# Two-layer graph network on one core: two of the four gate tiles move behind pair 4, the means shrink to two products, the ring of weights grows to ten

## The chip, the cores and the metric

The kernel runs on one core of a Trainium2 chip. Its engines work in parallel, each through its own list of instructions in order, and wait for one another on semaphores: TensorE (PE in the profile), VectorE (DVE), ScalarE (ACT), GpSimd (POOL) and SyncE (SP), whose queue issues most transfers. The metric is device time in microseconds (us) of one execution; lower is better.

## The reference, cut to what matters

```
h  = relu(layernorm(x));  x = x + graph_layer(h, adj)      # 16 batches, N = 512, D = 384
h  = relu(layernorm(x));  x = x + dense_attention(h, adj)

graph_layer: 12 heads of 32
  hw = h @ W;  th = tanh(hw)
  attn = th@w_src + (th@w_dst)^T;  leaky_relu;  -999 where no edge;  softmax
  out  = elu(attn @ hw + b)
  gate = sigmoid(h @ H_w.T + H_b)
  return gate * out + (1 - gate) * h
```

A node without any edge gets a uniform softmax, so its row is the mean of `hw` over the nodes. The kernel forms that mean apart, as (column sums of h)/N times W.

## The kernel before, in words

The program has a graph phase and a dense phase; the change lies in the first and at the seam. The graph phase is a sequence of slots (`graph_slots`). In slot b the engines attend over batch b (`att`), while the *front* of batch b+1 (`f`) is prepared and the tail of batch b-1 is finished. A slot has six steps, one for each pair of heads (`PAIRS`). Every engine runs an order written out by hand (the lists `front_before`, `front_after` on PE and ACT, `front` on DVE, and `lead` for work that belongs to the next phase).

For one pair, DVE writes eight tiles of unnormalised attention weights (`probabilities`: `g_prob`, 128x512 float32, a ring of 8), PE multiplies each of them with the features (two passes each, 16 matmul records into `g_ps_o`), ACT copies the result (`oT`), PE transposes it (`turn`, into `g_ps_t`), ACT copies it to `g_raw` (`turned`).

The front of a batch is this chain: DVE `front_norm` (statistics), POOL `front_norm` (the power, `g_rstd`), DVE `front_shift`, ACT `front_norm` (writes `g_h`), PE `front_transpose` (12 transposes, after pair 0), ACT and DVE `front_transposed` (high and low parts), PE `front_h` (36 products, behind pair 1), ACT tanh, PE `front_thT` and `front_adjT` (behind pair 2), PE `front_rows` (behind pair 3), DVE `front_rows` (maxima, minima and a clip, between pair 3 and pair 4), ACT `front_rows` (writes the exponentials `g_g_row` and `g_qb_rows`), PE `front_qbT` (behind pair 5), ACT `front_qb` (writes `g_qb`). SP stores `g_g_row` and spreads it over 128 partitions (`store_g`, `spread_g`: the operand `g_g_all` of the next slot's weights, two transfers of that front, then two more). With `g_qb` the next slot can begin: DVE `front_h2` scales the features, then writes the weights of pair 0.

At the head of slot b PE also makes the gate products of batch b (four tiles, 10 matmuls of 384 columns each: `gates`, with tile 1 of batch 0 in a bank of its own), the last `turn` of batch b-1, and the mean of batch b (`mean`, nine matmuls of 384 columns whose stationary operand repeats one column 128 times). For that ACT and DVE write `g_cs_hi` and `g_cs_lo` (128x384) in every front.

Three banks of PSUM take all results of the front in a fixed cycle (`front_uses`); a new use waits until the one three places before has been read.

In the last graph slot (att = 15) there is no front. `lead` fills it with the first steps of the dense phase for its batch 0: `first_transpose`, `first_qk`, and their copies on ACT and DVE (`first_transposed_hi`/`_lo`, `first_qk_hi`/`_lo`), all in the same step of the slot as on PE, and the weights' low parts (`weight_lo`). After it DVE finishes batch 15 (`finish`), SP stores it, and the dense phase begins: POOL makes the mask and adds the rest of batch 1 (`add_guest`), SP then stores x1 and loads the parts of batch 2, which POOL (`gather`) and ACT (`lone_share`) need. DVE and ACT open the dense phase with a wait for the store of batch 15's `g_raw`.

## Time and profile before

| | |
|---|---|
| median of 3 runs | 1842.83 us (1841.79 to 1845.67) |
| profiled execution | 1842.63 us, its span 1840.8 us |
| clock of TensorE granted, mean over the span | 0.994 of full speed |
| graph phase | from 0 to about 836 us of the span |
| dense phase | from there to the end |

Busy time on PE counts matmuls whose ends are modelled. Times in the rows count from the start of the span. A row of the timeline gives start, duration, engine, line of the kernel, operation, tile written and tile read, how many instructions, and in brackets the idle time ahead of it with what ended it.

### The profile page before, as it was taken

What the parts mean: (1) busy time and instruction counts of PE and PEld (TensorE: products, weight loads), DVE (VectorE), ACT (ScalarE), POOL (GpSimd) and SP (SyncE); (2) the same over time, 40 slices, a digit from 0 to 9 for tenths busy, and PEclk for the clock granted to TensorE, in tenths of its full rate; (3) what the DMA queues carried; (4) which work ended last, traced back from release to release, by engine and by line L of the source; (5) the groups of instructions that cost most, each with busy time, mean ns of one, the idle gap of its engine ahead of it and who ended that gap; (6) DMA issues with size and microseconds to landing.
All of it is one profiled execution on the core that took longest, in us unless ns stands there. A gap on an engine that the chain in (4) does not pass through costs nothing.

```text
span 1840.8 us, 30358 instructions
## 1 busy us (share of the span) xinstructions
PE 1761.6 (96%) x9360; PEld 1174.5 (64%) x9360; DVE 1500.6 (82%) x2973; ACT 1129.7 (61%) x2552; POOL 528.1 (29%) x558
## 2 busy tenths in 40 slices
PE   6999999999999999977999999999999999999999
PEld 4555555555555555535677777777777777777776
DVE  4888899999899898876787878878787888788765
ACT  5555655555554555526767766766776677667664
POOL 0000011111111011005445634553455445445110
PEclk9999999999999999998999999999999999999999
DMA  4343533344353344323432452355234424442221
GB/s 136 130 140 122 184 143 145 145 144 162 125 193 115 138 144 145 139 98 113 149 92 86 156 164 77 102 154 162 59 122 154 144 64 137 154 137 66 85 75 58
DMA packets 112323, 232.83 MB, mean 126 GB/s; under 512 B 13138, under 2 KB 75108, under 8 KB 112164
## 3 DMA queue, kind: packets, MB, share of 16 engines
q1 hardware_dynamic: 93444, 205.31, 32.4%
q10 hardware_dynamic: 18720, 25.58, 5.4%
q8 instruction: 77, 1.26, 0.3%
q14 instruction: 82, 0.67, 0.1%
HBM read 154.32 MB, written 63.95 MB: 119 GB/s over the span
## 4 chain that ended last, share of the span: by engine, by line
PE 83%; DVE 5%; issue 5%; ACT 4%; DMA 1%; POOL 1%; ACTq 0%; SPq 0%; DVEq 0%; POOLq 0%
PE g_ps_o L1111 18%; PE a_ps_f L1685 15%; PE g_ps_f L992 10%; PE a_ps_p L1739 9%; PE a_ps_o L1752 9%; PE a_ps_s L1728 4%; PE a_ps_s L1729 4%; PE a_ps_m L1685 4%; DVE g_prob L1246 3%; PE g_ps_t L1082 3%; PE g_ps_f L1061 2%; PE g_ps_f L1000 1%; ACT g_thT L867 1%; ACT g_h L834 1%; PE a_ps_m L1692 1%
## 5 line engine op out<-in xcount | busy, mean ns | idle before, releaser
L1246 DVE SCALAR_TENSOR_TENSOR g_prob<-g_g_all,g_qb,g_adjT 128x512 f32<-128x512 f32 x768 | 537.3, 769 | 60.4 <-PE g_ps_o L1111 58.7
L1622 ACT ACTIVATE a_prob<-a_prob,a_neg_max 128x512 f32<-128x512 f32 x384 | 274.5, 716 | 230.5 <-DVE a_neg_max L1843 228.0
L1111 PE MATMUL g_ps_o<-g_prob,g_h 128*33 128x512 f32 x1536 | 377.4, 601 | 8.7 <-DVE g_prob L1246 8.7
L1843 DVE CUSTOM_DVE_ANT_0 a_prob<-a_ps_s,a_mask 128x512 f32<-128x512 f32 x384 | 249.2, 685 | 74.5 <-PE a_ps_s L1729 72.5
L1739 PEld LDWEIGHTS a_ps_p<-a_ident,a_prob 128*128 128x128 f32 x1536 | 171.8, 141 | 109.6 <-issue 50.3
L1111 PEld LDWEIGHTS g_ps_o<-g_prob,g_h 128*33 128x33 f32 x1536 | 88.0, 111 | 238.9 <-issue 155.4
L1739 PE MATMUL a_ps_p<-a_ident,a_prob 128*128 128x128 f32 x1536 | 208.2, 277 | 14.8 <-DVE a_probT L1851 12.3
L769 POOL TENSOR_TENSOR g_rstd<-g_mv,a_minus_half 128x4 f32<-128x4 f32 x16 | 19.2, 1203 | 623.5 <-DVE g_mv L1166 616.0
L1851 DVE COPY a_probT<-a_ps_p 128x512 f32<-128x512 f32 x192 | 132.1, 688 | 77.1 <-PE a_ps_p L1739 75.3
L1752 PE MATMUL a_ps_o<-a_probT,a_v 128*64 128x512 f32 x768 | 187.2, 606 | 0.4 <-DVE a_context L1868 0.4
L1728 PE MATMUL a_ps_s<-a_half,a_half 128*128 128x512 f32 x384 | 156.7, 408 | 5.3 <-DVE a_neg_max L1843 2.8
L914 ACT ACTIVATE g_raw<-g_ps_t 128x256 f32<-128x256 f32 x96 | 36.9, 384 | 200.4 <-PE g_ps_t L1082 200.0
L1729 PE MATMUL a_ps_s<-a_half,a_half 128*128 128x512 f32 x384 | 151.2, 394 | 0.0
L268 POOL TENSOR_TENSOR a_raw<-a_raw,a_gate 128x384 f32<-128x384 f32 x64 | 68.4, 1068 | 216.6 <-DVE a_raw L328 216.6
L1628 ACT ACTIVATE a_probT<-a_ps_p 128x512 f32<-128x512 f32 x192 | 112.5, 586 | 28.0 <-PE a_ps_p L1739 27.1
L402 DVE SCALAR_TENSOR_TENSOR a_half<-a_ps_f,a_b_cols,a_half 64x512 fp32r<-64x512 f32 x130 | 97.4, 750 | 14.9 <-ACT a_half L390 11.4
L1752 PEld LDWEIGHTS a_ps_o<-a_probT,a_v 128*64 128x64 f32 x768 | 47.6, 136 | 89.4 <-issue 87.6
L390 ACT ACTIVATE a_half<-a_ps_f,a_b_cols 64x512 fp32r<-64x512 f32 x130 | 88.4, 680 | 4.7 <-PE a_ps_f L431 2.4
L260 POOL TENSOR_TENSOR a_raw<-a_raw,a_guest 128x384 f32<-128x384 f32 x64 | 62.2, 971 | 98.2 <-ACT a_guest L293 95.5
L254 POOL TENSOR_TENSOR a_raw<-a_raw 128x384 f32<-128x384 f32 x64 | 58.2, 909 | 99.2 <-DMA a_raw<-raw_scratch 99.2
L1082 PEld LDWEIGHTS g_ps_t<-a_ident,g_oT 128*128 128x128 f32 x384 | 41.3, 140 | 68.8 <-issue 67.0
L1728 PEld LDWEIGHTS a_ps_s<-a_half,a_half 128*128 128x128 f32 x384 | 72.7, 189 | 17.2 <-DVE a_neg_max L1843 4.0
(196 smaller groups left out, 3911.3 us busy)
## 6 DMA issues: line engine op xcount, KB each, us to landing
g_g_all<-g_rows_scratch SPq DMA_DIRECT2D x96, 512.0 KB, 5.8
raw_scratch<-g_raw SPq DMA_DIRECT2D x16, 794.0 KB, 3.4
a_raw<-raw_scratch SPq DMA_DIRECT2D x16, 794.0 KB, 6.0
g_xin<-x SPq DMA_DIRECT2D x16, 768.0 KB, 6.2
h_scratch<-g_h SPq DMA_DIRECT2D x16, 768.0 KB, 3.5
gate_scratch<-g_gate SPq DMA_DIRECT2D x16, 768.0 KB, 5.7
a_gate<-gate_scratch SPq DMA_DIRECT2D x16, 768.0 KB, 8.1
a_h<-h_scratch SPq DMA_DIRECT2D x16, 768.0 KB, 9.5
```

The lines of the kernel that those rows point to most:

```text
L992: mm = pe.matmul(out, lhs, rhs, start=n == 0, stop=n == len(terms) - 1)
L1111: pe.matmul(ps_o[pr % 2][64 * a:64 * a + GE + 1, :], h2[att.parity][:, m, h], prob[:, n % 8], start=m == 0, stop=m == NT - 1).then_inc(pro ...
L1246: dve.scalar_tensor_tensor(out=prob[:, n % 8], in0=g_all[:, g_slot(b, pr) + a], scalar=qb[p][:, m, h:h + 1], in1=adjT[p][:, m], op0=ALU.ma ...
L1622: act.activation(tile, tile, ACT.Exp, bias=neg_max[:, h, t:t + 1], scale=-1.0, accum_out=den[:, h, t:t + 1]).then_inc(exp_done.sem, 1)
L1628: act.activation(probT[:, 2 * (n % 2)], ps_p[0][:, :], ACT.Copy).then_inc(probT_act.sem, 1)
L1685: mm = pe.matmul(out, lhs, rhs, start=n == 0, stop=n == len(terms) - 1)
L1728: pe.matmul(ps_s[a][:, :], q, le.k_twice[at][a][:, :], start=True, stop=False)
L1729: pe.matmul(ps_s[a][:, :], q, le.k_rest[at][a][:, :], start=False, stop=True).then_inc(score_ready.sem, 1)
L1739: mm = pe.transpose(ps_p[a][:, t * P:(t + 1) * P], prob[:, prob_slot(b, g, t, a), m * P:(m + 1) * P], ident[:, :])
L1752: pe.matmul(ps_o[64 * a:64 * a + AE, :], v[b.parity][:, m, AE * h:AE * (h + 1)], probT[:, 2 * (n % 2) + a], start=m == 0, stop=m == NT - 1 ...
L1843: dve.tensor_tensor_reduce(out=prob[:, prob_slot(b, g, t, a)], in0=ps_s[a][:, :], in1=mask[b.parity][:, t], scale=-1.0 / AE ** 0.5, scalar ...
L1851: dve.tensor_copy(probT[:, 2 * (n % 2) + 1], ps_p[1][:, :]).then_inc(probT_dve.sem, 1)
```

## The change

Six edits come together.

1. Gate tiles 0 and 1 of the front's batch are made in the slot before, behind pair 4 (PE `gates(f, 0, 1)` behind the turn of pair 3, ACT `gates` behind the copy of pair 4); tiles 2 and 3 stay at the head of the next slot.
2. The mean is made twice in all instead of 16 times: `MEANS` has batches 0 and 1, and batches 2 to 15. The column sums of all batches are kept (`colsum`), ACT and DVE split them in `split_sums` (at the end of slots 0 and 14), PE multiplies in slots 1 and 15, and SP stores 2 and 14 rows at once.
3. The ring of `g_prob` has ten tiles instead of eight. The space comes from `hb32` and the smaller `cs_hi`, `cs_lo`.
4. DVE `front_rows` moves from between pairs 3 and 4 into the middle of pair 5, and ACT `front_rows` from step 4 to step 5, behind the two gate tiles.
5. In the last slot one of three transposes moves a step later on PE and ACT, the products of queries and keys too, and DVE's part of each is a step behind that of PE. `double_keys` moves from step 4 to 5.
6. DVE and ACT open the dense phase with waits for the stores of gates and means instead of that for the raw store of batch 15; POOL's wait goes, and DVE waits for the raw store only ahead of the first writes of `c_lo`.

```diff
+PROBS = 10
+MEANS = ((0, 2), (2, NBATCH))
+FIRST_TRANSPOSE_AT = {1: (0, 1), 2: (2,)}
...
             + [(("rows", 0), (clip_done, 1), (qbrow_done, 2))]
+            + [(("z", t), (tanh_done, t + 1)) for t in (0, 1)]
             + [(("qbT", 0), (qb_done, 1))]
-            + [(("z", t), (tanh_done, t + 1)) for t in range(NT)]
-            + [(("hm", 0), (hm_done, 1))]
+            + [(("z", t), (tanh_done, t + 1)) for t in (2, 3)]
+            + [(("gap", 0), (qb_done, 1))]
...
+            def split_sums(i):
+                first, last = MEANS[i]
+                act.wait_ge(hi_done.sem, hi_done.done(Batch(0, last - 1), KT))
+                if i > 0:
+                    act.wait_ge(hm_ready, i)
+                act.activation(cs_hi[:, :, 0:last - first], colsum[:, :, first:last], ACT.Identity, scale=1.0 / N
+                               ).then_inc(cshi_done, 1)
...
-            front_before = [[(front_norm,)], [], [(front_h, 3), (front_colsum,)], [], [(front_rows,)], []]
+            front_before = [[(front_norm,)], [], [(front_h, 3)], [], [], [(front_rows,)]]
             front_after = [[(front_transposed,)], [(front_h, 0, 1), (front_cast,), (front_h, 2)],
-                           [(front_thT,), (front_adjT,)], [], [], [(front_qb,)]]
+                           [(front_thT,), (front_adjT,)], [], [(gates, 0, 1)], [(front_qb,)]]
             def lead(at, pr):
+                if (at, pr) in ((0, 5), (LAST - 1, 5)):
+                    split_sums(0 if at == 0 else 1)
...
-            front_after = [[], [(front_h, 2, 3)], [(front_adjT,)], [], [], []]
+            front_after = [[], [(front_h, 2, 3)], [(front_adjT,)], [], [(gates, 0, 1)], []]
...
                 if att is not None:
-                    gates(att, *(range(2, NT) if att.index == 0 else range(NT)))
+                    gates(att, 2, 3)
...
-                if att is not None:
-                    mean(att)
+                if att is not None and att.index in (1, LAST):
+                    mean(0 if att.index == 1 else 1)
...
-                        dve.wait_ge(prob_used.sem, prob_used.done(b, n - 7))
+                        dve.wait_ge(prob_used.sem, prob_used.done(b, n - PROBS + 1))
...
-                     [[], [], [], [front_colsum]], [[], [], [front_rows], []], [[], [], [], []]]
+                     [[], [], [], [front_lone]], [[], [], [], []], [[], [front_rows], [], []]]
             def lead(at, pr):
+                if (at, pr) in ((0, 5), (LAST - 1, 5)):
+                    split_sums(0 if at == 0 else 1)
...
-                if at == LAST and pr in (2, 3):
-                    first_qk_lo(dve, le, pr - 2)
+                if at == LAST and pr in (4, 5):
+                    first_qk_lo(dve, le, pr - 4)
...
-            dve.wait_ge(stored.raw_out.sem(END), stored.raw_out.done(END))
+            dve.wait_ge(stored.gate_out.sem, stored.gate_out.done(END, 16))
+            dve.wait_ge(stored.hmean_out, 32)
```

On PE the place is the end of a slot. `g_ps_o` rows are the products of a pair, `g_ps_t` its turn, `g_qb_rows` the transposes of `front_qbT`, and `g_hw` rows belong to the gates. Before, from the rows' product (behind pair 3) to the first gate product of the next slot:

```order
L1061 MATMUL g_ps_f<-g_thT,g_wsd 128x512 x3
L1111 MATMUL g_ps_o<-g_prob,g_h_0 33x512 x8
L1082 MATMUL g_ps_t<-a_ident,g_oT 128x128 x4
L1111 MATMUL g_ps_o<-g_prob,g_h_0 33x512 x8
L1082 MATMUL g_ps_t<-a_ident,g_oT 128x128 x4
L1068 MATMUL g_ps_f<-a_ident,g_qb_rows 128x128 x4
L992 MATMUL g_ps_f<-g_hw_hi,g_hT_hi 128x384
```

Of the change the same place from the last products of gate tile 1 on:

```order
L1005 MATMUL g_ps_f<-g_hw_hi,g_hT_lo 128x384
L1005 MATMUL g_ps_f<-g_hb_rows,g_ones_r 128x384
L1123 MATMUL g_ps_o<-g_prob,g_h_0 33x512 x8
L1097 MATMUL g_ps_t<-a_ident,g_oT 128x128 x4
L1083 MATMUL g_ps_f<-a_ident,g_qb_rows 128x128 x4
L1005 MATMUL g_ps_f<-g_hw_hi,g_hT_hi 128x384
```

Twenty gate products now stand between pair 4 and pair 5, that is ahead of the transposes of `g_qb_rows`; before, all forty stood behind them.

On ACT the same place, before (`g_oT` is the copy of a pair, `g_raw` rows are `turned`):

```order
L966 ACTIVATE g_oT<-g_ps_o 128x512
L896 ACTIVATE g_g_row<-g_s_clip,g_ext 12x512
L899 ACTIVATE g_qb_rows<-g_ps_f,g_ext 12x512
L901 ACTIVATE g_qb_rows<-g_ps_f,g_ext 12x512
L914 ACTIVATE g_raw<-g_ps_t 128x4x64
L917 ACTIVATE g_raw<-g_ps_t 128x4x2
L966 ACTIVATE g_oT<-g_ps_o 128x512
```

and of the change:

```order
L979 ACTIVATE g_oT<-g_ps_o 128x512
L880 ACTIVATE g_gate<-g_ps_f 128x384
L883 ACTIVATE g_gate<-g_gate 128x384
L880 ACTIVATE g_gate<-g_ps_f 128x384
L883 ACTIVATE g_gate<-g_gate 128x384
L905 ACTIVATE g_g_row<-g_s_clip,g_ext 12x512
L908 ACTIVATE g_qb_rows<-g_ps_f,g_ext 12x512
L910 ACTIVATE g_qb_rows<-g_ps_f,g_ext 12x512
L923 ACTIVATE g_raw<-g_ps_t 128x4x64
```

The row that the next slot's `g_g_all` comes from now stands behind the copy of pair 4 and behind both gate tiles, so behind PE's twenty gate products.

On DVE the place is the last graph slot, steps 1 to 5, before:

```order
L317 TENSOR_TENSOR a_w_lo_54<-a_stage_58,a_w_hi_50 128x1152
L373 TENSOR_TENSOR a_hT_lo<-a_ps_f,a_hT_hi 128x512 x3
L1246 SCALAR_TENSOR_TENSOR g_prob<-g_g_all,g_qb,g_adjT 128x512 x8
L402 SCALAR_TENSOR_TENSOR a_half_62<-a_ps_f,a_b_cols,a_half_62 64x512
L402 SCALAR_TENSOR_TENSOR a_half_63<-a_ps_f,a_b_cols,a_half_63 64x512
L1246 SCALAR_TENSOR_TENSOR g_prob<-g_g_all,g_qb,g_adjT 128x512 x8
L402 SCALAR_TENSOR_TENSOR a_half_68<-a_ps_f,a_b_cols,a_half_64 64x512
```

and of the change:

```order
L320 TENSOR_TENSOR a_w_lo_54<-a_stage_58,a_w_hi_50 128x1152
L1258 SCALAR_TENSOR_TENSOR g_prob<-g_g_all,g_qb,g_adjT 128x512 x8
L376 TENSOR_TENSOR a_hT_lo<-a_ps_f,a_hT_hi 128x512 x2
L1258 SCALAR_TENSOR_TENSOR g_prob<-g_g_all,g_qb,g_adjT 128x512 x8
L376 TENSOR_TENSOR a_hT_lo<-a_ps_f,a_hT_hi 128x512
L1258 SCALAR_TENSOR_TENSOR g_prob<-g_g_all,g_qb,g_adjT 128x512 x8
L405 SCALAR_TENSOR_TENSOR a_half_62<-a_ps_f,a_b_cols,a_half_62 64x512
```

Every piece that waits for PE and ACT (`a_hT_lo`, `a_half`) now has one more pair's weights ahead of it.

## Rows read from the trace of the kernel before

**Rows 1.** Page, busy time and share of the span of each engine
```profile
PE 1761.6 (96%) x9360; PEld 1174.5 (64%) x9360; DVE 1500.6 (82%) x2973; ACT 1129.7 (61%) x2552; POOL 528.1 (29%) x558
```

**Rows 2.** Timeline of PE, from slot 8's head to its end
```profile
429.57 0.42 PE L992 MATMUL g_ps_f<-g_hw_hi,g_hT_hi 128*128 128x384 f32 x1
...
436.97 0.42 PE L992 MATMUL g_ps_f<-g_w_hi,g_cs_hi 128*128 128x384 f32 x1
...
438.74 3.63 PE L1111 MATMUL g_ps_o<-g_prob,g_h 128*33 128x512 f32 x16
...
444.12 3.63 PE L1111 MATMUL g_ps_o<-g_prob,g_h 128*33 128x512 f32 x16
...
468.77 3.63 PE L1111 MATMUL g_ps_o<-g_prob,g_h 128*33 128x512 f32 x16
...
472.92 5.01 PE L1111 MATMUL g_ps_o<-g_prob,g_h 128*33 128x512 f32 x16
477.86 0.66 PE L1082 MATMUL g_ps_t<-a_ident,g_oT 128*128 128x128 f32 x4
```

**Rows 3.** Timeline of DVE, the same slot
```profile
430.67 1.76 DVE L1227 TENSOR_TENSOR g_h<-g_hs,g_qb 128x1536 f32<-128x1536 f32 x1 [0.59 <-ACT g_qb L909]
...
433.11 7.21 DVE L1246 SCALAR_TENSOR_TENSOR g_prob<-g_g_all,g_qb,g_adjT 128x512 f32<-128x512 f32 x8
440.25 0.15 DVE L1172 SCALAR_TENSOR_TENSOR g_shift<-g_mv,g_rstd 128x4 f32<-128x4 f32 x1
...
471.46 5.37 DVE L1246 SCALAR_TENSOR_TENSOR g_prob<-g_g_all,g_qb,g_adjT 128x512 f32<-128x512 f32 x8
...
479.04 0.17 DVE L1166 TENSOR_SCALAR g_mv<-g_mv 128x4 f32<-128x4 f32 x1
```

**Rows 4.** Timeline of ACT, the same slot
```profile
430.23 0.34 ACT L909 ACTIVATE g_qb<-g_ps_f 128x176 f32<-128x176 f32 x1
...
471.71 0.72 ACT L896 ACTIVATE g_g_row<-g_s_clip,g_ext 12x512 f32<-12x512 f32 x1 [4.46 <-DVE g_s_clip L1218]
...
479.37 0.34 ACT L909 ACTIVATE g_qb<-g_ps_f 128x176 f32<-128x176 f32 x1
```

**Rows 5.** Timeline of DVE, head of slot 1
```profile
88.23 1.76 DVE L1227 TENSOR_TENSOR g_h<-g_hs,g_qb 128x1536 f32<-128x1536 f32 x1 [0.59 <-ACT g_qb L909]
...
95.30 0.15 DVE L1172 SCALAR_TENSOR_TENSOR g_shift<-g_mv,g_rstd 128x4 f32<-128x4 f32 x1
```

**Rows 6.** Timeline of PE, pair 1 of slot 1
```profile
101.30 1.91 PE L1111 MATMUL g_ps_o<-g_prob,g_h 128*33 128x512 f32 x8
```

**Rows 7.** Line L909 over the whole span: count, duration, first and last start
```profile
L909 ACT ACTIVATE g_qb<-g_ps_f x16: 317/338/338, 40.0 to 776.0; 128x176 f32<-128x176 f32 x16
```

**Rows 8.** Timeline of POOL, head of slot 8
```profile
431.15 2.00 POOL L268 TENSOR_TENSOR a_raw<-a_raw,a_gate 128x384 f32<-128x384 f32 x1
...
435.93 1.20 POOL L270 TENSOR_TENSOR a_raw<-a_raw,a_h 128x384 f32<-128x384 f32 x1
```

**Rows 9.** Timeline of ACT, first front, ahead of slot 0
```profile
37.02 0.72 ACT L896 ACTIVATE g_g_row<-g_s_clip,g_ext 12x512 f32<-12x512 f32 x1 [4.79 <-DVE g_s_clip L1218]
```

**Rows 10.** Timeline of DVE, pair 0 of slot 0
```profile
43.36 5.39 DVE L1246 SCALAR_TENSOR_TENSOR g_prob<-g_g_all,g_qb,g_adjT 128x512 f32<-128x512 f32 x8 [1.11 <-DMA g_g_all<-g_rows_scratch]
```

**Rows 11.** Timeline of ACT, end of slot 14
```profile
771.42 2.50 ACT L306 ACTIVATE a_h<-a_h,a_shift,a_rstd 128x384 f32<-128x384 f32 x4
```

**Rows 12.** Timeline of DVE, last graph slot and the seam
```profile
806.86 1.53 DVE L402 SCALAR_TENSOR_TENSOR a_half<-a_ps_f,a_b_cols,a_half 64x512 fp32r<-64x512 f32 x2 [4.61 <-ACT a_half L390]
...
835.85 0.45 DVE L1261 RECIPROCAL g_raw<-g_dn 128x48 f32<-128x48 f32 x1
839.83 0.09 DVE L1920 MEMSET a_rdn<- 128x32 f32 x1 [3.53 <-DMA raw_scratch<-g_raw]
```

**Rows 13.** Timeline of POOL, the seam
```profile
838.86 3.58 POOL L278 TENSOR_TENSOR a_h<-a_raw,a_guest 128x384 f32<-128x384 f32 x4
849.15 0.83 POOL L254 TENSOR_TENSOR a_raw<-a_raw 128x384 f32<-128x384 f32 x1 [6.71 <-DMA a_raw<-raw_scratch]
```

More of the change, by code:

```diff
@@ L600, in wait_bank, with prob_slot @@
                 pe.wait_ge(done.sem, done.done(batch, count if n >= 0 else count - done.per_batch))
[L602 to L603 removed]
         G_AHEAD = 2
+        def prob_slot(b, n):
+            return (b.index * GH * NT + n) % PROBS
         def g_slot(b, pr):
@@ L656, in store_gate, with store_mean @@
                 sp.dma_start(parts["gate"][batch.index, :, :, :], gate[:, :, :]).then_inc(gate_out.sem, 16)
-                sp.wait_ge(hm_done.sem, hm_done.done(batch, 1))
+            def store_mean(i):
+                first, last = MEANS[i]
+                sp.wait_ge(hm_done, i + 1)
                 sp.sem_inc(alone_sp, 1)
-                sp.dma_start(parts["hmean"][batch.index, :, :], hmean[0:1, :]).then_inc(hmean_out.sem, 16)
+                sp.dma_start(parts["hmean"][first:last, 0, :], hmean[0:last - first, :]).then_inc(hmean_out, 16)
             def store_raw(batch):
@@ L685, in stored_parts @@
                     sp.sem_inc(alone_sp, 1)
-                for s in (gate_out, hmean_out):
-                    sp.wait_ge(s.sem, s.done(b, 16))
-                    sp.sem_inc(alone_sp, 1)
+                sp.wait_ge(gate_out.sem, gate_out.done(b, 16))
+                sp.sem_inc(alone_sp, 1)
+                sp.wait_ge(hmean_out, 16 if b.index < MEANS[0][1] else 32)
+                sp.sem_inc(alone_sp, 1)
             def load_weights(n, w):
@@ L737, in slot @@
                         spread_g(front, pr)
+                if at in (1, LAST):
+                    store_mean(0 if at == 1 else 1)
                 if at in (2, 9):
@@ L867, in front_thT, with gates @@
                     act.activation(thT[:, k], bank("thT", k)[:, :], ACT.Copy).then_inc(thT_done.sem, 1)
-            def gates(f):
+            def gates(f, *tiles):
                 act.wait_ge(gate_out.sem, gate_out.done(f, 0))
-                for t in range(NT):
+                for t in tiles:
                     act.wait_ge(z_ready.sem, z_ready.done(f, t + 1))
-                    act.activation(gate[:, t], gate_bank(f, t)[:, 0:D], ACT.Tanh, scale=0.5
+                    act.activation(gate[:, t], bank("z", t)[:, 0:D], ACT.Tanh, scale=0.5
                                    ).then_inc(tanh_done.sem, 1)
@@ L876, in gates, with mean @@
                     act.activation(gate[:, t], gate[:, t], ACT.Copy, bias=0.5, scale=0.5).then_inc(gate_done.sem, 1)
-            def mean(f):
-                act.wait_ge(hmean_out.sem, hmean_out.done(f, 0))
-                act.wait_ge(hm_ready.sem, hm_ready.done(f, 1))
-                act.activation(hmean[:, :], bank("hm")[:, 0:D], ACT.Copy).then_inc(hm_done.sem, 1)
+            def mean(i):
+                rows = MEANS[i][1] - MEANS[i][0]
+                if i > 0:
+                    act.wait_ge(hmean_out, 16 * i)
+                act.wait_ge(hm_ready, i + 1)
+                act.activation(hmean[0:rows, :], bank("gap")[0:rows, 0:D], ACT.Copy).then_inc(hm_done, 1)
             def front_adjT(f):
@@ L950, in slot @@
                     if att is not None and pr == 0:
-                        gates(att)
+                        gates(att, 2, 3)
                     if tail is not None and pr == 0:
                         turned(tail, PAIRS - 1)
-                    if att is not None and pr == 0:
-                        mean(att)
+                    if (at, pr) == (1, 0):
+                        mean(0)
+                    if (at, pr) == (LAST, 0):
+                        mean(1)
                     if f is not None:
@@ L1036, in gates, with mean @@
                 front_linear(f, "z", tiles, hw_hi, hw_lo, z_ready)
-            def mean(f):
-                pe.wait_ge(cshi_done.sem, cshi_done.done(f, 1))
-                pe.wait_ge(cslo_done.sem, cslo_done.done(f, 1))
-                wait_bank(pe, f, "hm")
-                split_product(bank("hm")[:, 0:D], [(cs_hi[:, k], cs_lo[:, k], w_hi[:, k], w_lo[:, k])
-                                                   for k in range(KT)]).then_inc(hm_ready.sem, 1)
+            def mean(i):
+                rows = MEANS[i][1] - MEANS[i][0]
+                pe.wait_ge(cshi_done, i + 1)
+                pe.wait_ge(cslo_done, i + 1)
+                wait_bank(pe, Batch(0, 1 if i == 0 else LAST), "gap")
+                split_product(bank("gap")[0:rows, 0:D],
+                              [(cs_hi[:, k, 0:rows], cs_lo[:, k, 0:rows], w_hi[:, k], w_lo[:, k])
+                               for k in range(KT)]).then_inc(hm_ready, 1)
             def front_thT(f):
@@ L1118, in slot @@
                             step(f, *args)
-                    if att is None and f is not None and pr == 4:
-                        gates(f, 0, 1)
                     if att is not None and att.index == LAST:
@@ L1278, in lead @@
                     weight_lo(dve, le, 1)
-                    for k in range(KT):
+                if at == LAST and pr - 1 in FIRST_TRANSPOSE_AT:
+                    for k in FIRST_TRANSPOSE_AT[pr - 1]:
                         first_transposed_lo(dve, le, k)
-                if at == LAST and pr in (2, 3):
-                    first_qk_lo(dve, le, pr - 2)
+                if at == LAST and pr in (4, 5):
+                    first_qk_lo(dve, le, pr - 4)
                 if (at, pr) == (LAST, 5):
```

95 lines of the change are left out of this document (43 added, 52 removed).

## The prediction

> **What bounds the kernel now.** The page comes first: PE is busy 96% of the span, DVE 82% [rows 1]. That alone would say that every product taken from PE is time won. The timeline of one slot says otherwise, and the reader is to see two parts in it. I call *head* the stretch from `front_qb` on ACT (L909, which frees the slot) to the start of pair 1 on PE, and *body* the rest, to the next L909.
>
> In slot 8 the body runs from 444.12 [rows 2] to 479.37 [rows 4], 35.25 us, and PE works through it in order: pairs 1 to 5 with the front's products between them. Its only slack is pair 5: 5.01 us where the other pairs take 3.63 [rows 2], since DVE starts its eight weights only at 471.46 [rows 3], 1.46 us ahead of PE.
>
> The head has two chains side by side. PE: 40 gate products from 429.57 and a turn of 0.35, the mean from 436.97 to 438.74 (1.77), pair 0, 12 transposes [rows 2]. DVE: `front_h2`, eight weights, the shift (L1172), then ACT writes `g_h` and PE transposes it. From the shift to pair 1 it is 440.25 to 444.12, 3.87 us [rows 2, 3]. So
>
> head = the longer of PE's chain and (L909 to shift) + 3.87.
>
> Slot 1 shows PE's chain alone: L909 stands 0.43 ahead of `front_h2` in slot 8 (430.23, 430.67 [rows 3, 4]), so at 87.80 in slot 1 [rows 5], and pair 1 starts at 101.30 [rows 6]: 13.50. DVE had its shift at 95.30, 7.50 after L909, and would have allowed 11.37. In slot 8 the shift comes at 10.02 (430.23 to 440.25), and the head is 13.89: there DVE bounds it. The difference is POOL: its tiles for the layer's end run from 431.15 to 437.13 [rows 8], and the eight weights beside them take 7.21 us, where those of slot 0 take 5.39 [rows 3, 10]. The two chains are thus nearly balanced, at 48.77 a slot when PE bounds it and up to some 51 when DVE does. From slot 0 to slot 15 it is 736.0 us [rows 7], of which 47.8 belong to slot 0.
>
> **The body.** Two gate tiles, 20 of the 40 products, are (436.97 - 429.57 - 0.35)/2 = 3.5 us [rows 2]. They were in the head and now stand between pairs 4 and 5, on the way to the transposes of `g_qb_rows`. Given back there: pair 5 has all its weights when PE comes, 5.01 - 3.63 = 1.4. DVE can write n = 42 some 1.2 us after pair 4 starts, then the rows' 2.6 us and four weights (2.7): done 7.8 us after pair 4's start, while PE reaches pair 5 at 4.15 + 3.5 = 7.65 (468.77 to 472.92 is 4.15 [rows 2]). Ten tiles of ring serve just this, and nothing else. The body becomes 35.25 + 3.5 - 1.4 = 37.35.
>
> **The head.** PE's chain loses 3.5 (two tiles) and 1.8 (the mean): 13.5 - 5.3 = 8.2. DVE's chain now bounds every head, and nothing in the change shortens it but POOL's timing. So what comes off PE here is worth nothing below (L909 to shift) + 3.87. A slot is (L909 to shift) + 3.87 + 37.35 = (L909 to shift) + 41.2. With the 7.5 of slot 1 it would be 48.7, the old 48.77: the move and the means cancel, at best. I take these values of L909 to shift:
>
> - *The row of g.* ACT writes `g_g_row` behind both gate tiles, which end with PE's products: 1.1 us after pair 5 starts on PE, not 1.2 ahead of it (471.71 against 472.92 [rows 2, 4]). From that row to the first weight it was 43.36 - 37.02 = 6.34 in slot 0, where DVE waited for this transfer [rows 9, 10]. Pair 5's start to L909 is now 6.45 - 1.4 = 5.05. So the first weight may start at 1.1 + 6.3 - 5.05 = 2.4 after L909, against 90.00 - 87.80 = 2.2 by `front_h2`'s end; with other transfers about up to 2.9. I take 2.5: a slot without POOL (2, 12) has its shift at 7.8.
> - *POOL.* DVE ends the statistics of the next batch at 479.21 of slot 8, 0.16 ahead of L909 [rows 3, 4]; now 2.4 to 2.5 ahead, for L909 moves 3.5 - 1.4 later, and the rows' arithmetic stands earlier than the last four weights. POOL starts its layer-end tiles 0.92 after L909 [rows 4, 8]; now 1.5 ahead of it, while DVE is idle. Alone such a tile takes 0.9 (3.58/4 [rows 13]). So two are gone before `front_h2`, a third is held by it, and only what is left meets the weights. The price by the rows: in slot 8 four tiles put the shift from 7.5 to 10.0, of which about 0.6 fall to each that meets weights. Slots 4 to 6 (three tiles): 8.35. Slots 7, 8, 9, 14 (four): 9.1. Slots 3 and 10 (two, but they wait for a transfer and meet weights): 8.8. Slot 11 (six): 10.3. Slot 13 (four, and DVE's `elu` delays the statistics): 9.8.
> - *Slot 1.* DVE's `split_sums` stands ahead of the statistics and waits for ACT's, which stands behind L909. Behind it are queued 2.45 us of statistics, then `front_h2`, then all weights: 2.9 later than in slot 1 now, 10.4. Slot 15 has the wait too, but no statistics: 0.2.
>
> The sum over slots 1 to 14 is 10.4 + 2 x 7.8 + 3 x 8.35 + 4 x 9.1 + 2 x 8.8 + 10.3 + 9.8 = 125.2, and with 14 x 41.2 it is 702.0; ACT's `g_h` of the dense phase (2.50 us [rows 11]) stands ahead of `front_rows` in slot 14 and no longer fits into an idle stretch: +1.4. So 703.4 against 736.0 - 47.8 = 688.2: **+15**.
>
> In that price of POOL a rule of the Trainium skill can be weighed. Its page "SBUF — State Buffer", section "Who interferes with whom", says that a DVE instruction with two SBUF inputs and a GpSimd instruction that reads SBUF exclude each other for the whole instruction. The weights are such an instruction, and the trace agrees in kind (7.21 against 5.39), but three tiles met the weights of slot 8 for 1.8 us, less than their length. By the rule each tile that is left would cost about its 0.9 instead of 0.6, and the sum would be about 5 us more.
>
> **The start.** In the first front the gates also stand ahead of `g_g_row`, which goes from 37.02 to about 38.7 (PE's second tile ends at 37.6, tanh and affine follow): +1.7, and slot 0 has the longer body, +2.1. **+3.8**.
>
> **The last slot.** DVE waits for ACT's `a_half` 4.6 and 4.5 us (one such row stands in [rows 12]), 2.1 ahead of pair 1 for ring space, 0.8 for the last `a_hT_lo`. All four go: each has a pair's weights (5.4) in front. Counting DVE from L909: weights start at 3.6 (row of g, late by ACT's 2.5), six pairs 32, `finish` 0.7, low parts of the weights 2.6, `a_hT_lo` 1.9, two `a_half` 3.1: 43.9; then the last two low parts with ACT's copy behind the `double_keys` issues and the last turn, 4.5: 48.4. Before it was 776.0 to 836.3, 60.3 [rows 7, 12]. **-11.9.** The bound from below is PE: 3.5 + 1.8 + 6 x 3.6 + turns 3.6 + 6 for the lead, 37: DVE bounds it.
>
> **The seam.** The 3.53 us of DVE's wait [rows 12] are worth nothing: POOL's mask starts when DVE enters the dense phase, `add_guest` ends at 842.44, and the load behind it frees POOL's gather at 849.15 [rows 13] and ACT after it. That chain starts at the end of `finish`, too, and does not see the raw store. 0, at most -1.2 if the first maxima counted.
>
> **Sum:** 15.2 + 3.8 - 11.9 = +7.1 on the profiled 1842.63, about 1850. The median of the runs, 1842.83, lies 0.2 above the profiled one: 1850.
>
> **The rivals.**
>
> *POOL and the row of g cost nothing* (12%). If the earlier power lets POOL finish outside of the weights everywhere and the transfer lands in time, L909 to shift is 7.5 in 13 slots: 107.9 instead of 125.2, -17.3: 1833, faster. For it speaks that DVE idles some 2.9 us in each head; against it that two tiles take 1.8 of them and slots 3, 10, 11 and 13 have more. It decides from a mean of 8.4 over slots 1 to 14, where I have 8.9.
>
> *POOL gives nothing back* (14%). Then the old shifts stand (in all 132.5, with 2.9 more in slot 1 and the row of g where POOL is absent, about 138): +13, 1863.
>
> *The granted clock falls in the heads* (8%). PE idles more there, and a fall costs about half of some 3 us where PE is on the path. Ten of them would give +15. Slot 0 speaks against it: DVE-bound weights and waiting transposes at full clock.
>
> *The last slot gives half* (8%), because PE's lead is late for DVE again: 1856.
>
> **How the numbers follow.** The forecast holds 58%, its own range 1844 to 1856. The whole range reaches down toward the first rival and up to just short of the second: 1839 to 1862. A measurement here tells about 0.2%, 3.7 us. Faster by more than that: the first rival and a little of the forecast's tail, 0.15. Within: 0.14. Slower: 0.71.
>
> **What the profile after would show.** Right: forty products split into twenty behind pair 4; pair 5 at 3.6 us; PE idle in the head; every head 3.87 longer than L909 to shift; L909 to L909 49 to 52 us, the longest in slots 1 and 11; the last slot near 48 us. Wrong: a head shorter than shift + 3.87, L909 to L909 below 48.7, DVE waiting for `g_g_all` for over 1 us in each slot (then slower), or an earlier first score that moves the whole dense phase.

## The result and the profile after

The changed kernel takes 1850.73 us (median of 6 runs, 1848.67 to 1852.03), the one before 1843.7 us in the same comparison (6 runs, 1841.79 to 1845.7): a ratio of 1.0034, 95% interval 1.0023 to 1.0044. It is slower, by 0.3%; the forecast was 1850.

The page of the kernel after, busy time of each engine and the chain that ended last, its shares by engine:

```profile
span 1848.6 us, 29995 instructions
...
PE 1756.7 (95%) x9234; PEld 1150.9 (62%) x9234; DVE 1479.5 (80%) x2959; ACT 1114.9 (60%) x2524; POOL 518.2 (28%) x558
...
PE 76%; DVE 7%; issue 6%; ACT 6%; DMA 3%; POOL 1%; ACTq 0%; SPq 0%; DVEq 0%; POOLq 0%
```

Against [rows 1] PE and DVE have less to do and the span is 7.8 us longer. So busy time did not decide it, and the stretches have to be read. Timeline of PE in slot 8 of the kernel after (L1123 are the pairs, L1015 the transposes), to be laid beside [rows 2]:

```profile
446.28 5.59 PE L1123 MATMUL g_ps_o<-g_prob,g_h 128*33 128x512 f32 x16 [0.74 <-DVE g_prob L1258]
451.81 0.76 PE L1015 MATMUL g_ps_f<-a_ident,g_h 128*128 128x128 f32 x2
452.84 0.33 PE L1015 MATMUL g_ps_f<-a_ident,g_h 128*128 128x128 f32 x1 [0.27 <-ACT g_h L842]
...
454.57 3.63 PE L1123 MATMUL g_ps_o<-g_prob,g_h 128*33 128x512 f32 x16
...
479.25 3.63 PE L1123 MATMUL g_ps_o<-g_prob,g_h 128*33 128x512 f32 x16
...
486.89 3.63 PE L1123 MATMUL g_ps_o<-g_prob,g_h 128*33 128x512 f32 x16
```

Pair 0 takes 5.59 where its products need 3.63: PE now waits for weights. Pair 5 no longer waits between its products (3.63, before 5.01), but stands 7.64 behind pair 4, where it stood 4.15. The other side of the same head, DVE (L1258 the weights, L1182 the shift) and POOL:

```profile
439.22 0.17 DVE L1176 TENSOR_SCALAR g_mv<-g_mv 128x4 f32<-128x4 f32 x1
442.45 2.26 DVE L1239 TENSOR_TENSOR g_h<-g_hs,g_qb 128x1536 f32<-128x1536 f32 x1 [3.05 <-ACT g_qb L918]
444.63 0.87 DVE L1243 COPY g_h<-g_qb 128x48 f32<-128x48 f32 x1
445.39 5.38 DVE L1258 SCALAR_TENSOR_TENSOR g_prob<-g_g_all,g_qb,g_adjT 128x512 f32<-128x512 f32 x8
450.69 0.15 DVE L1182 SCALAR_TENSOR_TENSOR g_shift<-g_mv,g_rstd 128x4 f32<-128x4 f32 x1
```

```profile
439.47 1.02 POOL L777 TENSOR_TENSOR g_rstd<-g_mv,a_minus_half 128x4 f32<-128x4 f32 x1 [43.17 <-DVE g_mv L1176]
440.46 0.86 POOL L271 TENSOR_TENSOR a_raw<-a_raw,a_gate 128x384 f32<-128x384 f32 x1
441.40 0.86 POOL L273 TENSOR_TENSOR a_raw<-a_raw,a_h 128x384 f32<-128x384 f32 x1
442.22 0.86 POOL L271 TENSOR_TENSOR a_raw<-a_raw,a_gate 128x384 f32<-128x384 f32 x1
443.17 2.26 POOL L273 TENSOR_TENSOR a_raw<-a_raw,a_h 128x384 f32<-128x384 f32 x1
```

And ACT's `front_qb` over the span, and the one that opens slot 9:

```profile
L918 ACT ACTIVATE g_qb<-g_ps_f x16: 311/338/338, 42.4 to 795.1; 128x176 f32<-128x176 f32 x16
```

```profile
491.96 0.34 ACT L918 ACTIVATE g_qb<-g_ps_f 128x176 f32<-128x176 f32 x1
```

`front_qb` of slot 8 starts at 442.01 (442.45 less the 0.44 that `front_h2` stands behind it). DVE idles 3.05 us ahead of `front_h2`. POOL has two tiles done by then. The third runs until 443.08 and holds `front_h2`, which takes 2.26 where it took 1.76 in [rows 3]; the fourth is held by `front_h2` in turn and lasts 2.26. The eight weights run undisturbed in 5.38, against 7.21 in [rows 3]. The shift comes 8.68 after `front_qb` (before 10.02), pair 1 at 12.56, which is the shift and 3.88. From there to the next `front_qb`, the body, it is 491.96 - 454.57 = 37.39 (before 35.25). The head is 1.3 shorter and the body 2.1 longer.

### The profile page after: what moved, and what is told of

It is laid out like the page before. It is cut to its first block, busy times and chain, and to the rows that moved or that the text cites. A ratio compares the mean times of both kernels' runs of the same rounds, so it can differ in the third digit from the quotient of the medians.

```text
span 1848.6 us, 29995 instructions
## 1 busy us (share of the span) xinstructions
PE 1756.7 (95%) x9234; PEld 1150.9 (62%) x9234; DVE 1479.5 (80%) x2959; ACT 1114.9 (60%) x2524; POOL 518.2 (28%) x558
## 4 chain that ended last, share of the span: by engine, by line
PE 76%; DVE 7%; issue 6%; ACT 6%; DMA 3%; POOL 1%; ACTq 0%; SPq 0%; DVEq 0%; POOLq 0%
PE a_ps_f L1700 15%; PE g_ps_o L1123 14%; PE a_ps_p L1754 9%; PE a_ps_o L1767 9%; PE g_ps_f L1005 8%; DVE g_prob L1258 5%; PE a_ps_s L1743 4%; PE a_ps_s L1744 4%; PE a_ps_m L1700 4%; PE g_ps_t L1097 2%; PE g_ps_f L1076 2%; ACT g_h L842 2%; DMA g_g_all<-g_rows_scratch 2%; PE g_ps_f L1015 1%; ACT g_thT L874 1%
## 5 line engine op out<-in xcount | busy, mean ns | idle before, releaser
L1258 DVE SCALAR_TENSOR_TENSOR g_prob<-g_g_all,g_qb,g_adjT 128x512 f32<-128x512 f32 x768 | 524.3, 749 | 59.8 <-PE g_ps_o L1123 55.3
L1123 PE MATMUL g_ps_o<-g_prob,g_h 128*33 128x512 f32 x1536 | 387.8, 597 | 10.5 <-DVE g_prob L1258 10.5
L1123 PEld LDWEIGHTS g_ps_o<-g_prob,g_h 128*33 128x33 f32 x1536 | 86.9, 110 | 253.1 <-issue 149.5
L1754 PEld LDWEIGHTS a_ps_p<-a_ident,a_prob 128*128 128x128 f32 x1536 | 171.7, 141 | 110.5 <-issue 50.3
L271 POOL TENSOR_TENSOR a_raw<-a_raw,a_gate 128x384 f32<-128x384 f32 x64 | 64.4, 1006 | 216.3 <-DVE a_raw L331 216.3
L842 ACT ACTIVATE g_h<-g_xin,g_shift,g_rstd 128x384 f32<-128x384 f32 x64 | 40.0, 696 | 75.3 <-DVE g_shift L1182 75.3
```

What stands on the lines that cost most here:

```text
L1123: pe.matmul(ps_o[pr % 2][64 * a:64 * a + GE + 1, :], h2[att.parity][:, m, h], prob[:, prob_slot(att, n)], start=m == 0, stop=m == NT - 1). ...
L1258: dve.scalar_tensor_tensor(out=prob[:, prob_slot(b, n)], in0=g_all[:, g_slot(b, pr) + a], scalar=qb[p][:, m, h:h + 1], in1=adjT[p][:, m], ...
L1754: mm = pe.transpose(ps_p[a][:, t * P:(t + 1) * P], prob[:, prob_slot(b, g, t, a), m * P:(m + 1) * P], ident[:, :])
```

## The experiments

Ten kernels ran. Each is told with the difference to the kernel it starts from, cut to what matters; `...` marks what is left out. L909 of the rows before has another number in each kernel, so it is called `front_qb` here; a slot runs from its start to the next one's, read from the timeline of ACT.

**Gates back at the head.** From the kernel after (the first lines are the cycle of PSUM banks, which follows the new order):

```diff
-            + [(("z", t), (tanh_done, t + 1)) for t in (0, 1)]
             + [(("qbT", 0), (qb_done, 1))]
-            + [(("z", t), (tanh_done, t + 1)) for t in (2, 3)]
-            + [(("gap", 0), (qb_done, 1))]
+            + [(("z", t), (tanh_done, t + 1)) for t in range(NT)]
+            + [(("gap", 0), (tanh_done, 2))]
...
-            front_after = [[], [(front_h, 2, 3)], [(front_adjT,)], [], [(gates, 0, 1)], []]
+            front_after = [[], [(front_h, 2, 3)], [(front_adjT,)], [], [], []]
...
-                    gates(att, 2, 3)
+                    gates(att, 0, 1, 2, 3)
```

> The kernel after, with all four gate tiles back at the head of a slot, behind front_qb's products, as before the change; the means in two products, ten tiles of ring, the rows of g a pair later, the last slot's lead and the seam stay as changed. Theory (the place of the two gate tiles is the loss: behind pair 4 they stand in the body, which nothing covers, and in the head PE was only the second-longest chain): the body falls from 37.35 to about 34.5 us, the start of pair 1 still comes 3.87 us after the shift in every slot, since PE's chain in the head is 13.5 - 1.8 = 11.7 and DVE's is longer nearly everywhere; front_qb to shift goes back to about what it was before the change, 133 to 136 summed over slots 1 to 14 where the kernel after has 123.7. Sum 14 x (34.5 + 3.87) + 135 = 672, against 702.6: -30, and some -2 in slot 0. About 1818 us, faster than both kernels. Rival A (PE's total work sets the time, wherever the gates stand): 1848 to 1852, as after. Rival B (the body does not shrink, because DVE bounds it and not the gate products): the slots stay at 49 to 51 us and the time is 1845 or more.

Measured: 1823.39 us, ratio to before 0.9882 (0.9867 to 0.9897). Between `front_qb` of slot 1 and of slot 15 lie 678.7 us, where the kernel after has 702.6 and the one before 688.2. PE in slot 8:

```profile
432.54 4.30 PE L1122 MATMUL g_ps_o<-g_prob,g_h 128*33 128x512 f32 x16
...
439.54 3.63 PE L1122 MATMUL g_ps_o<-g_prob,g_h 128*33 128x512 f32 x16
...
464.19 3.63 PE L1122 MATMUL g_ps_o<-g_prob,g_h 128*33 128x512 f32 x16
...
468.34 4.67 PE L1122 MATMUL g_ps_o<-g_prob,g_h 128*33 128x512 f32 x16
```

The body fell to 34.90 (the next `front_qb` starts at 474.44), 0.4 more than expected, since pair 5 still stretches to 4.67; fourteen times that is the 5 us by which 1818 was too low. `front_qb` to shift is back at 10.02. So the place of two gate tiles is all of the change's loss, and more: it costs 27 us, and everything else in the change together is a gain of 21 us on the kernel before. Rivals A and B fall.

**GpSimd later.** From the kernel after:

```diff
+                if f is not None and (at in GATHER_AT or at in BLEND_AT or at == 9):
+                    pool.wait_ge(h_ready.sem, h_ready.done(f, 1))
                 if at in GATHER_AT:
```

> The kernel after, with one wait more on GpSimd: in the slots with layer-end tiles it starts them only when ACT has written the last front_h tile of the next batch (in the body, behind pair 1), so that they meet none of the weights of pair 0 and not front_h2. Theory (in every head DVE's chain from front_qb to the shift is what the end waits for, and GpSimd's tiles are what makes it longer than 7.8): front_qb to shift falls to 7.8 to 8.0 in slots 3 to 11, 13 and 14, stays 10.2 in slot 1, and the start of pair 1 follows at shift + 3.87. The sum over slots 1 to 14 falls from 123.7 to about 110, so -12 to -14; nothing is lost in the body if DVE has slack there, up to 5 us if its weights in the body are stretched enough to hold PE. 1836 to 1842 us. Rival A (the tiles only move their price from the head into the body, since DVE bounds the body as well): no change, 1848 to 1852, with heads shorter and bodies longer by the same. Rival B (the row of g bounds the head once GpSimd is gone: its transfer lands 2.3 to 2.8 after front_qb and the weights wait for it): part of the gain, shift at 8.3 or more, 1843 or more.

Measured: 1841.05 us, 0.9976 (0.9964 to 0.9987) to before, which puts it some 10 under the kernel after and inside the forecast, at its upper end. Slots 3 to 12 take 48.9 to 49.4 us, with shifts at 7.6 to 8.1, and each is shift + 3.87 + 37.4: the body did not notice the tiles that were moved into it. The theory holds there. Rival B is seen in slot 13 (shift at 9.12, behind a late row of g) and rival A in slot 14, where pair 2 comes to wait 1 us for weights. The shifts of slots 1 to 14 sum to 112.7, where about 110 were expected.

**The last slot alone.** From the kernel before:

```diff
-                if (at, pr) == (LAST, 1):
-                    for k in range(KT):
-                        first_transposed_hi(act, le, k)
+                if at == LAST and pr in FIRST_TRANSPOSE_AT:
+                    for k in FIRST_TRANSPOSE_AT[pr]:
+                        first_transposed_hi(act, le, k)
-                if at == LAST and pr in (2, 3):
-                    first_qk_hi(act, le, pr - 2)
+                if at == LAST and pr in (3, 4):
+                    first_qk_hi(act, le, pr - 3)
...
```

These are the lines on ACT; PE, DVE and `double_keys` are changed as in edit 5.

> The kernel before, with one part of the change alone: in the last graph slot the lead of the dense phase (transposes, then the two products of queries and keys) stands a pair later. Theory (DVE waited 4.6 and 4.5 us there for ACT's a_half, 2.1 for ring space and 0.8 for the last a_hT_lo; with a pair of weights in front of each the waits vanish): the last slot goes from 60.3 to 48.2 us as in the kernel after, and all of it reaches the end: 1831 us, -12. Rival (the last slot's gain needs the two gate tiles out of its head, or ten tiles of ring): less than half of it, 1837 or more. Slots 0 to 14 unchanged in both.

Measured: 1832.77 us, 0.9931 (0.9916 to 0.9946): -12.0. DVE at that place, the row that answers to the first of [rows 12]:

```profile
813.06 1.53 DVE L403 SCALAR_TENSOR_TENSOR a_half<-a_ps_f,a_b_cols,a_half 64x512 fp32r<-64x512 f32 x2
```

It has no brackets: no wait is left. The last slot takes 49.1 us in the trace, 11.3 less than before and 0.9 more than expected. So the part is worth nearly all of its gain by itself, and the rival, which left it less than half, falls.

**The row of g first.** From the kernel after, on ACT:

```diff
-            front_before = [[(front_norm,)], [], [(front_h, 3)], [], [], [(front_rows,)]]
+            front_before = [[(front_norm,)], [], [(front_h, 3)], [], [], [(front_rows,), (gates, 0, 1)]]
...
-                           [(front_thT,), (front_adjT,)], [], [(gates, 0, 1)], [(front_qb,)]]
+                           [(front_thT,), (front_adjT,)], [], [], [(front_qb,)]]
```

> The kernel after, with one order changed on ACT: front_rows (the row of g and its store) stands ahead of tanh and affine of gate tiles 0 and 1, not behind them. The gate tiles of ACT then follow behind it, ahead of front_qb. Theory (the row of g costs little in a plain slot, since it lands at 2.3 to 2.8 us after front_qb while DVE is free for the weights at 2.4; it costs where it lands late: slot 0, 13, 14 and 15): the row is written some 2.2 earlier; slots 0 and 13 to 15 gain 1 us each, slot 14's body the 1.4 of ACT's g_h only in part, the start 1.5, the others 0.1 to 0.3: -3 to -6, 1845 to 1848 us. Rival A (every slot waits for the row by its full lateness): -1 us or more in each of the 15 slots, 1835 or less. Rival B (ACT's gate tiles now delay front_qb instead, since they stand between the rows and it): slower than after by up to 2 us a slot.

Measured: 1845.83 us, 1.0005 (0.9996 to 1.0014), -5 against the kernel after. In slot 8 nothing changes (shift at 8.68 in both). Slot 2 gains 0.4, slot 12 0.35, slots 3 and 10 0.2 each; slot 14 goes from 51.28 to 49.96, and slot 0 from 50.08 to 49.12. With 0.8 in slot 15 it comes to some 4 us in the trace. The total is the theory's: the row was a cost in a few slots, not in each. Its parts are not all as expected. Slot 13 gains nothing: its weights start 0.75 earlier and are stretched 0.75 longer by POOL. Slot 14 gains all of its 1.3 in the body, where only a part was expected.

**Ring of eight.** From the kernel after: `PROBS = 8` in place of 10.

> The kernel after with one size changed: eight tiles of ring for the weights, as before the change, and not ten. Theory, counted from the start of pair 4 on PE (its first tile is given back after 0.45): n = 40 and 41 are written by 1.8, the rows take 2.6, six more weights 4.0: 8.5. PE comes to pair 5 at 7.65 behind the two gate tiles and takes 3.6 for it, so the last weight is there before its product: pair 5 keeps its 3.04 us from first to last product, a slot keeps its length, 1850 to 1852 us. So the two tiles more buy nothing where the gate tiles stand in the body, against the prediction's sentence that they serve to close pair 5. Rival (the ten tiles are what closed pair 5, as the prediction says): pair 5 takes 0.7 to 1.4 more in each of fifteen slots, 1861 to 1871 us.

Measured: 1858.51 us, 1.0073 (1.0058 to 1.0089). Neither the theory nor its rival. Pair 5 keeps its 3.63, as the theory said, but the slots are longer by up to 1.1 us, nearly all of it in the heads where POOL works: from `front_qb` to shift it is 132.2 in slots 1 to 14, 8.5 more than with ten tiles. DVE in slot 8:

```profile
443.17 0.17 DVE L1176 TENSOR_SCALAR g_mv<-g_mv 128x4 f32<-128x4 f32 x1
445.01 1.89 DVE L1239 TENSOR_TENSOR g_h<-g_hs,g_qb 128x1536 f32<-128x1536 f32 x1 [1.66 <-ACT g_qb L918]
446.82 0.87 DVE L1243 COPY g_h<-g_qb 128x48 f32<-128x48 f32 x1
447.58 6.65 DVE L1258 SCALAR_TENSOR_TENSOR g_prob<-g_g_all,g_qb,g_adjT 128x512 f32<-128x512 f32 x8
```

The statistics that release POOL end 1.2 us ahead of `front_qb` (443.34 against 444.57), where with ten tiles they ended 2.6 ahead. POOL starts later, and the weights are stretched to 6.65. So the two more tiles are worth 7 to 8 us here, and through GpSimd's start. The forecast had also misread where DVE's rows stand: four weights of pair 5 are in front of them, not two (the last weight ends 9.1 after the start of pair 4, not 8.5).

**The means alone.** From the kernel before: the two products of means, with gates, ring, rows, last slot and seam as before.

```diff
-                if att is not None:
-                    mean(att)
+                if att is not None and att.index in (1, LAST):
+                    mean(0 if att.index == 1 else 1)
```

> The kernel before with one part of the change alone: the means of all batches in two products, in slots 1 and 15, in place of one a slot; gates, ring of eight, rows of g, last slot and seam as before. Theory (PE's chain in the head falls by 1.6 to 1.8, and only the slots where PE's chain bounded the head, 2, 3, 5, 6, 10 and 12, gain, each down to shift + 3.87 or PE's new chain; the body stays 35.25): the heads gain 1.6, 0.8, 0.3, 0.3, 0.8 and 1.6, slot 1 loses 0.5 since split_sums waits there, and with slot 0 the sum is -5: 1839 to 1841 us. Rival A (each of the fifteen products taken away is time won, 1.77 each): -23, 1822. Rival B (no difference): 1844.

Measured: 1839.24 us, 0.997 (0.9961 to 0.9979): -6.2. From `front_qb` of slot 1 to that of slot 15 it is 683.5 us, 4.7 less than before, and it is where the theory puts it: slots 2 and 12 give 1.6 each, 3 and 10 0.8 each, 8 nothing. Slot 1 costs 0.55. Fourteen products of 1.77 taken from PE, 25 us of its busy time, give 6: rival A falls. The trace does not hold all of these 6.2 us: the profiled execution is 2.6 faster than that of the kernel before (the others lie between 1837.5 and 1843.5). In it slot 0 is 0.8 longer and the last slot 1.1, in which the granted clock is 0.89 over the slot, before 0.93.

**The seam alone.** From the kernel before, only edit 6:

```diff
-            dve.wait_ge(stored.raw_out.sem(END), stored.raw_out.done(END))
+            dve.wait_ge(stored.gate_out.sem, stored.gate_out.done(END, 16))
+            dve.wait_ge(stored.hmean_out.sem, stored.hmean_out.done(END, 16))
...
```

ACT has the same, POOL's wait is gone, and DVE waits for the raw store ahead of `c_lo`.

> The kernel before with one part of the change alone: ACT, DVE and GpSimd enter the dense phase without waiting for the store of the raw output. Theory (the chain that sets the dense phase's start runs from finish over GpSimd's mask, add_guest and its load; the 3.53 us that DVE waited were beside it): 0, the time of before, ratio within 0.999 to 1.001. Rival A (the first maxima count): -1.2, ratio 0.9993. Rival B (DVE's 3.53 us are on the path): -3.5, ratio 0.998.

Measured: 1846.12 us, 1.0001 (0.9992 to 1.001). DVE and POOL at the seam, which answer to [rows 12, 13]:

```profile
836.88 0.09 DVE L1923 MEMSET a_rdn<- 128x32 f32 x1 [0.34 <-issue]
839.32 0.69 DVE L1843 CUSTOM_DVE_ANT_0 a_prob<-a_ps_s,a_mask 128x512 f32<-128x512 f32 x1 [2.35 <-PE a_ps_s L1729]
```

```profile
849.69 0.83 POOL L254 TENSOR_TENSOR a_raw<-a_raw 128x384 f32<-128x384 f32 x1 [6.98 <-DMA a_raw<-raw_scratch]
```

DVE's 3.53 us shrink to 0.34, and it waits 2.35 for PE's first scores instead. POOL's gather, 12.85 after `finish` before (836.30 to 849.15), is 13.15 after it here (836.54 to 849.69). The theory holds; B falls, for its 0.998 lies outside of the interval. An effect of 1 us either way (A) is inside the interval.

**The split later.** From the kernel after, on DVE: `split_sums` moves from the end of slots 0 and 14 behind `front_norm` of slots 1 and 15.

> The kernel after with one order changed on DVE: in slots 1 and 15 split_sums stands behind the statistics of the next batch and ahead of front_h2, no longer ahead of the statistics. Theory (in slot 1 the wait for ACT's high parts holds 2.45 us of statistics, front_h2 and all weights): front_h2 of slot 1 goes from 3.10 to about 0.8 after front_qb, the shift from 10.17 to 7.9, and the slot from 51.4 to 49.1; slot 15, without statistics, stays: -2.3, 1848 us, ratio to before 1.002. Rival (GpSimd's rstd, which waits for the statistics, or the row of g hold the slot anyway): 0 to -1, 1850 to 1851.

Measured: 1850.32 us, 1.0028 (1.0017 to 1.0039), not the 1848 of the theory but in the rival's range. The time can't tell it from the kernel after. In the trace slot 1 falls from 51.41 to 49.70, so 1.7 of the 2.3; the rest went to the row of g, which now is last:

```profile
94.33 0.17 DVE L1201 SCALAR_TENSOR_TENSOR g_cs_lo<-g_colsum,g_cs_hi 128x6 fp32r<-128x6 f32 x1 [3.23 <-ACT g_cs_hi L859]
94.44 1.76 DVE L1239 TENSOR_TENSOR g_h<-g_hs,g_qb 128x1536 f32<-128x1536 f32 x1
96.12 0.21 DVE L1243 COPY g_h<-g_qb 128x48 f32<-128x48 f32 x1
96.84 5.39 DVE L1258 SCALAR_TENSOR_TENSOR g_prob<-g_g_all,g_qb,g_adjT 128x512 f32<-128x512 f32 x8 [0.52 <-DMA g_g_all<-g_rows_scratch]
```

Of the 1.7 not all is left: slots 1 to 14 together are 0.9 shorter than in the kernel after, since slots 10, 12 and 13 take 0.2 to 0.3 longer each. A gain of 0.9 is inside the interval. The profiled execution also began its slot 0 1.4 later than that of the kernel after, which no edit explains (see the start, below).

**The best of it.** Gates home, GpSimd later, split later, together.

> The kernel gates_home (both gate tiles back at the head, the rest as changed), with GpSimd's layer-end tiles started only behind ACT's last front_h tile, and with DVE's split_sums of slots 1 and 15 moved behind the statistics of the next batch. Theory (a slot is body plus the longer of PE's chain and shift + 3.87): with GpSimd out of the heads the shift comes at 7.6 to 8.2 after front_qb in every slot, the head is PE's 11.94 (slots 2 and 12 of gates_home show it), the body stays at 34.90, a slot takes 46.84 and fourteen of them 656 where gates_home took 678.7: -23, 1800 us; slot 13, where the elu delays the statistics, may keep 1. Rival A (with less slack the weights that GpSimd now stretches in the body hold PE there): periods of 47.5 to 49 in slots 3 to 11, 13 and 14, and 1808 or more. Rival B (no gain on gates_home): 1820 or more.

Measured: 1802.52 us, 0.9768 (0.9753 to 0.9782), 43 us faster than the kernel before. From slot 2 to slot 13 every slot takes 46.81 to 46.84. DVE in slot 8:

```profile
417.50 1.76 DVE L1240 TENSOR_TENSOR g_h<-g_hs,g_qb 128x1536 f32<-128x1536 f32 x1 [0.59 <-ACT g_qb L919]
419.17 0.20 DVE L1244 COPY g_h<-g_qb 128x48 f32<-128x48 f32 x1
419.27 5.39 DVE L1259 SCALAR_TENSOR_TENSOR g_prob<-g_g_all,g_qb,g_adjT 128x512 f32<-128x512 f32 x8
424.57 0.15 DVE L1183 SCALAR_TENSOR_TENSOR g_shift<-g_mv,g_rstd 128x4 f32<-128x4 f32 x1
...
432.34 7.76 DVE L1259 SCALAR_TENSOR_TENSOR g_prob<-g_g_all,g_qb,g_adjT 128x512 f32<-128x512 f32 x8
```

The shift is at 7.50 after `front_qb` in every slot from 3 to 11. The same four POOL tiles still stretch eight weights (5.39 to 7.76), but these are the weights of pair 2, which DVE makes well ahead of PE: PE waits for none of them but in slot 14 (0.6). The head is PE's, 11.94, and the forecast of 1800 from slots 2 and 12 of the first experiment held. Slot 14 takes 47.58 and slot 13, which was to keep 1, nothing.

**The best with a ring of eight.** `PROBS = 8` in place of 10.

> The kernel best with eight tiles of ring and not ten. Theory (here no gate tiles stand ahead of pair 5, PE comes to it 4.15 after pair 4 and DVE's last weight bounds it): the last weight comes at 8.5 after the start of pair 4 in place of 7.8, so pair 5 takes 0.4 to 0.7 more and the body goes from 34.90 to 35.3 or 35.6: +6 to +10 over fifteen slots, 1809 to 1813 us. Rival (the ring is not what bounds pair 5, but only DVE's place of the rows): no change, 1801 to 1804.

Measured: 1824.69 us, 0.9892 (0.9876 to 0.9909), +22 where I expected 6 to 10. PE in slot 8:

```profile
465.06 3.63 PE L1124 MATMUL g_ps_o<-g_prob,g_h 128*33 128x512 f32 x16
...
469.21 1.91 PE L1124 MATMUL g_ps_o<-g_prob,g_h 128*33 128x512 f32 x8
472.24 3.03 PE L1124 MATMUL g_ps_o<-g_prob,g_h 128*33 128x512 f32 x8 [1.12 <-DVE g_prob L1259]
```

and its last four weights on DVE:

```profile
471.45 2.72 DVE L1259 SCALAR_TENSOR_TENSOR g_prob<-g_g_all,g_qb,g_adjT 128x512 f32<-128x512 f32 x4
```

Pair 5 takes 6.06, 1.4 more than with ten tiles (4.67), in each of fifteen slots: 21 us. The direction was right and the size wrong, by the same miscount as above: four weights of pair 5 stand ahead of the rows and four behind. With eight tiles the last ends 9.1 after the start of pair 4 (474.17 - 465.06), with ten 7.7.

This run also prices the place of DVE's rows, which was not tested alone. With eight tiles and the rows ahead of pair 5's weights (the kernel before) pair 5 takes 5.01, with the rows in their middle 6.06. So that part of edit 4 costs 1.05 a slot and the ten tiles give 1.4: together 0.35, some 5 us over fifteen slots. With 12 for the last slot and 6 for the means that is 23, against the 21 that the first experiment measured for all of them.

## Why the prediction was right

**The frame.** Head = shift + 3.87 held in slots 0 to 14 of the kernel after. PE's chain, put at 8.2, bounded none of them: the earliest shift, 7.86 in slot 12, already asks for 11.73. With all gates at the head PE's chain is seen again, 11.94. The rule of two chains also gave the times of four further kernels (gates home, GpSimd later, means alone, best), the worst by 5.4 us.

**The body.** Forecast 37.35, measured 37.39. Its two parts: +3.5 (pair 1 to pair 5, 28.80 before, 32.32 after) and -1.4 (pair 5 to `front_qb`, 6.45 and 5.07). One sentence in this step failed, that the ten tiles "serve just this, and nothing else": with eight tiles pair 5 still takes 3.63 behind two gate tiles, and what ten tiles give the kernel after is 7 to 8 us through POOL's start. One place is to be set right: before the change DVE's `front_rows` stood between pairs 4 and 5, not 3 and 4. Its clip starts at 470.74, and pair 5's eight weights follow at 471.46 [rows 3].

**The head and POOL.** `front_qb` to shift over slots 1 to 14: forecast 125.2, measured 123.7, before 132.5. Slot by slot the largest errors are 0.3 to 0.4: slot 8 8.68 (9.1), slot 14 8.68 (9.1), slot 11 9.95 (10.3), slot 3 9.11 (8.8). When the statistics end, in us before `front_qb` of slot 8, goes with the shift: 0.15 and 10.02 (before, and gates home), 1.2 and 9.59 (ring of eight), 2.6 and 8.68 (after), and with no tile in the head 7.70 (GpSimd later). These kernels differ in other ways too. GpSimd later alone changes nothing but POOL's time, and it shows that POOL is what lengthens the head.

How the price comes about was right only in part. The prediction put it on the weights, 0.6 for each tile that meets them. Where tiles do meet them that is about so: eight weights take 6.70 in slots 3 and 10 and 6.59 in slot 11 (two tiles each), 6.12 in slot 7 (one), so 0.6 to 0.75 a tile. But in slots 4, 5, 6, 8, 9 and 14 no tile meets them, and all eight take 5.38. There the tiles cost what they add to `front_h2` (2.26 in slot 8, up to 2.41, for 1.76) or to the small copy behind it (0.87 to 1.03 for 0.20), which the prediction left at nothing. That 8.35 and 9.1 came within 0.4 is in these slots partly luck.

**The row of g** was put at 2.4 to 2.9 after `front_qb`; it landed at 2.3 to 2.8 in all slots but 0, 13 and 15, where it came 3.5 to 3.8 after. Rows first shows the whole of its lateness to be worth 4 to 5 us.

**Slots 1 and 14.** Slot 1 has its shift at 10.17 (10.4). In slot 14 there are 1.33 more between pair 5 and `front_qb` (1.4). `front_qb` to `front_qb` is 49.1 to 51.4, the longest slots are 1, 14 and 11. The "some 51" for the longest slot before the change was 50.3.

**The terms.**

- Slots 1 to 14: +14.5 (forecast 15.2).
- Start: +4.7 (3.8). `front_qb` of slot 0 came 2.4 later, not 1.7, and slot 0 is 2.2 longer (2.1). The traces tell what of the 2.4 belongs to the change. From DVE's clip of the first front to `front_qb` it is 3.91 before and 3.90 in the last slot alone, whose start is the same, but 5.51 after: 1.6 by the change. The other 0.8 already stand at the clip (36.05, 36.87), and there the last slot alone, with an unchanged start, has 1.1.
- Last slot: -12.1 (-11.9). The kernel before also had a granted clock of 0.93 over it, the one after 0.99; what part of the 12.1 that is was not told apart.
- Seam and dense phase: +0.7 (0). POOL's gather comes 13.67 after the end of `finish`, before 12.85. The seam alone shows 0.3 of that; the rest is not traced.

Together 7.8 between the spans, forecast 7.1. The medians differ by 7.0. The terms are off by -0.7, +0.9, -0.2 and +0.7: that the medians meet the 7.1 within 0.1 is luck.

**The rivals.** That POOL and the row of g cost nothing needed a mean of 8.4 over slots 1 to 14; it is 8.83. That POOL gives nothing back asked for 132.5 or more, and it is 123.7. The clock: the granted clock is 1.00 from 94 to 770 us, heads included, and a pair's products keep their 3.63 in every slot. That the last slot gives half: it gave all of it. That each tile costs its whole 0.9, some 5 us more in all, is not borne out: the sum of the shifts is 1.5 below the forecast, not above it.
